# An attention and expert block: expert chunks between score pairs, alternating sum banks, and both norms on GpSimd

### What does this kernel compute?

```python
h = layernorm(x) * (1 + ca) + sa                 # x: 8 items of 512 tokens, 128 wide
q = h in 16 heads of 8
attn = softmax(q @ q.T * 8**-0.5 * m)            # m: 1 where token indices agree mod 8, else a weight
x = x + ga * (attn @ q)
h = layernorm(x) * (1 + cb) + sb
p = softmax(h @ router_w.T + router_b)           # 16 experts
gate = top 6 of p, divided by their sum
x = x + gb * sum_e (h @ expert_w[e]) * gate[:, e]
# sa .. gb: rows of silu(c) @ wmod, one set for each item
```

### What does the change do?

- The body's chunk of a step is put between the step's two score pairs on PE (a second chunk of a step after the sums), and the table of steps with chunks is spread: no step but 2 and 4 has two tail chunks.
- The sums of a head group go to bank 4 or 5 by the group's parity, and their transposes into the same bank; a start of sums waits for the VectorE read of two groups before. The transposes of the norms use bank 4 (the last item's second norm included).
- The moments of the second norm move from step 7 to step 3, its Newton steps on GpSimd from step 8 to step 4, where one run does both norms; the subtract and the multiply of both norms go from VectorE to GpSimd, as two operations of 128x512 each, at step 5 and step 7.
- The gate `ga` is multiplied into the values by GpSimd when it copies them, and the VectorE product by it after the sums is gone.
- The guard row is kept as 128 rows of 128 in place of 16 rows of 512, and is computed at step 11 in place of steps 8 and 9; it is stored with four DMAs for one.
- The router skips the division of the softmax, by which the top 6 are unchanged, and folds its sum into the later divisor.

The core of the diff:

```diff
-    TAIL = {0: 2, 1: 1, 2: 2, 3: 2, 4: 1, 5: 1, 6: 1, 7: 1, 8: 1, 10: 1}
+    TAIL = {0: 1, 1: 1, 2: 2, 3: 1, 4: 2, 5: 1, 6: 1, 7: 1, 8: 1, 9: 1, 10: 1}
     HEAD = {13: 1, 14: 1, 15: 1}
...
-        SUMS, TURN, EXPERT = 4, 5, 6
+        TURN, EXPERT = 5, 6
+        SUM_BANKS = (4, TURN)
+        GUARD_AT = slice(2 * P, 3 * P)
...
             def store_guard(b):
                 apart(sp, guard_done, b + 1)
-                sp.dma_start(guard_scr[b], g_parts[:, :, :]).then_inc(guard_stored, 16)
+                for i in range(NT):
+                    sp.dma_start(guard_scr[b, :, :, i * P:(i + 1) * P],
+                                 g_parts[VW * i:VW * i + HEADS, :, :]).then_inc(guard_stored, 16)
...
+            def both_newton(b, head, prep):                                   # GpSimd
+                if prep:
+                    pool.wait_ge(seeded, b + 2)
+                if head:
+                    pool.wait_ge(seeded2, b)
+                newton(pool, nwt, b + 1, BOTH if prep and head else FIRST if prep else SECOND, rstd_done)
+
+            def centre(dst, k, n, ready, centred_s):
+                apart(pool, rstd_done, ready)
+                pool.tensor_tensor(dst[:, :, :], xt[:, n], mv[:, k, :, 0].unsqueeze(2).to_broadcast([P, NT, D]),
+                                   ALU.subtract).then_inc(centred_s, 1)
+
+            def scale(dst, k, count, centred_s, done):
+                pool.wait_ge(centred_s, count)
+                pool.tensor_tensor(dst[:, :, :], dst[:, :, :], nr[:, 2, k, :].unsqueeze(2).to_broadcast([P, NT, D]),
+                                   ALU.mult).then_inc(done, 1)
+
+            def first_norm(n):
+                apart(pool, vals_done, n * NG)
+                apart(pool, hT_turned, n)
+                centre(xs, 0, n, n + 1, centred)
+                scale(xs, 0, n, centred, xs_done)
+
+            def second_norm(n):
+                apart(pool, h2_turned, n)
+                centre(xs2, 1, n, n + 3, centred2)
+                scale(xs2, 1, n + 1, centred2, xs2_done)
...
                 src = xs[:, :, :].rearrange("p i (h d) -> p i h d", d=HD)[:, :, HG * t:HG * t + HG, :]
-                pool.tensor_copy(vals[:, :, HG * t:HG * t + HG, 0:HD], src).then_inc(vals_done, 1)
+                gate_ = rows(0, b).rearrange("p i (h d) -> p i h d", d=HD)[:, :, HG * t:HG * t + HG, :]
+                pool.tensor_tensor(vals[:, :, HG * t:HG * t + HG, 0:HD], src, gate_, ALU.mult).then_inc(vals_done, 1)
...
                     if s == 0 and not (isinstance(b, int) and b == 0):        # GpSimd's body
                         put_vals(b, NG - 2)
-                    if s == 1 and prep:
-                        newton(pool, nwt, b + 1, nr, seeded, rstd_done)
+                    if s == 2:
+                        put_vals(b, NG - 1)
                     if s == 4:
-                        put_vals(b, NG - 1)
-                    if s == 7 and prep:
+                        both_newton(b, head, prep)
+                    if s == 5 and prep:
+                        first_norm(b + 1)
+                    if s == 7 and head:
+                        second_norm(b - 1)
+                    if s == 8 and prep:
                         squares(b + 1)
-                    if s == 8 and head:
-                        newton(pool, nwt2, b - 1, nr2, seeded2, rstd2_done)
...
                 dve.tensor_tensor(att[:, :, :, :], src[:, :, :, 0:HD],        # VectorE, after the sums
                                   rden[:, :, :].unsqueeze(3).to_broadcast([P, NT, HG, HD]),
                                   ALU.mult).then_inc(att_done, 1)
                 dve.wait_ge(att_done, g + 1)
-                dve.tensor_tensor(att_step[:, :, :], att[:, :, :, :].rearrange("p i h d -> p i (h d)"),
-                                  rows(0, b)[:, :, cols], ALU.mult).then_inc(den_chain, 1)
-                dve.wait_ge(den_chain, 2 * g + 2)
                 apart(dve, based, b + 1)
-                dve.tensor_tensor(xt[:, b, :, cols], xt[:, b, :, cols], att_step[:, :, :],
-                                  ALU.add).then_inc(x2_done, 1)
+                dve.tensor_tensor(xt[:, b, :, cols], xt[:, b, :, cols],
+                                  att[:, :, :, :].rearrange("p i h d -> p i (h d)"), ALU.add).then_inc(x2_done, 1)
...
                         prep_ln(b + 1)                                        # VectorE's body
-                    if s == 5 and prep:
-                        prep_xs(b + 1)
-                    if s == 7 and head:
+                    if s == 3 and head:
                         second_moments(b - 1)
                     if s == 8 and prep:
                         scale_h(b + 1)
-                        guard(b + 1)
                     if s == 9 and prep:
-                        guard_out(b + 1)
                         first_rest(b + 1)
-                    if s == 9 and head:
-                        second_ln(b - 1)
                     if s == 10 and prep:
                         third_parts(b + 1)
                     if s == 11 and prep:
-                        guard_rest(b + 1)
+                        guard(b + 1)
+                        guard_out(b + 1, head)
...
-                    scores(b, t, hh)                                          # TensorE's body
+                    mine = chunks(b, s, tail, head, prep)
+                    scores(b, t, hh, 0)
+                    for n, q in mine[:1]:
+                        experts(n, q)
+                    scores(b, t, hh, 1)
...
-                    first_experts = s in (4, 8, 10)
-                    if first_experts:
-                        chunks(b, s, tail, head, prep)
...
                         sums(g - 1, (t - 1) % NG, NT - 1)
+                    for n, q in mine[1:]:
+                        experts(n, q)
...
-                    if s == 6 and prep:
+                    if s == 7 and prep:
                         pe.wait_ge(att_done, b * NG + 1)
                         prep_turn(b + 1)
-                    if s == 8 and prep:
-                        pe.wait_ge(hT_done, b + 2)
-                        prep_guard(b + 1)
                     if s == 10 and head:
                         pe.wait_ge(att_done, b * NG + 2)
                         h2_turn(b - 1)
-                    if s == 11 and head:
-                        route(b - 1)
-                    if not first_experts:
-                        chunks(b, s, tail, head, prep)
+                    if s == 11:
+                        if head:
+                            pe.wait_ge(h2_done, b)
+                        else:
+                            pe.wait_ge(att_done, b * NG + 2)
+                        if prep:
+                            prep_guard(b + 1)
+                        if head:
+                            route(b - 1)
```

More of the change, by code:

```diff
@@ L244, in adaln_block @@
         xs2_done = sem("xs2_done")
+        centred = sem("centred")
+        centred2 = sem("centred2")
         h2_turned = sem("h2_turned")
@@ L340, in wait_drained, with newton @@
             eng.wait_ge(drain_vec if on else drain_act, count)
-        def newton(eng, chain, n, nrt, seeded_s, done):
-            eng.wait_ge(seeded_s, n + 1)
+        FIRST, SECOND = slice(0, 1), slice(1, 2)
+        BOTH = slice(0, 2)
+        def newton(eng, chain, n, norms, done):
             chain.start(eng, n)
-            y, u = nrt[:, 2, :], nrt[:, 3, :]
+            y, u, half = nr[:, 2, norms, :], nr[:, 3, norms, :], nr[:, 1, norms, :]
             for k in range(3):
                 chain.link(eng.tensor_tensor(u, y, y, ALU.mult))
-                chain.link(eng.tensor_tensor(u, u, nrt[:, 1, :], ALU.mult), alone=True)
+                chain.link(eng.tensor_tensor(u, u, half, ALU.mult), alone=True)
                 chain.link(eng.tensor_scalar(u, u, 1.5, None, ALU.add))
@@ L438, in _ @@
             load(0, 0)
-            sp.wait_ge(guard_stored, 16)
+            sp.wait_ge(guard_stored, 64)
             load_guard(0, 0)
@@ L526, in body @@
                     if s == 10 and prep:
-                        guard_first(b + 1)
                         base(b + 1)
                     if s == 11 and prep:
+                        guard_first(b + 1)
+                    if s == 12 and prep:
                         guard_second(b + 1)
-                    if s == 12 and prep:
                         put_vals(b + 1, 1)
@@ L635, in h_out @@
             def h_out(n):
+                bank = TURN if isinstance(n, int) and n == 0 else SUM_BANKS[0]
                 act.wait_ge(hT_turned, n + 1)
@@ L640, in h_out @@
                 after(act, guard_psum, n)
-                act.activation(h3[:, PLAIN, :], ps[:, TURN, :], ACT.Identity, bias=modT[:, 0, bass.ds(n, 1)],
+                act.activation(h3[:, PLAIN, :], ps[:, bank, :], ACT.Identity, bias=modT[:, 0, bass.ds(n, 1)],
                                scale=modT[:, 1, bass.ds(n, 1)]).then_inc(hT_done, 1)
@@ L666, in h2_out @@
```

(93 more changed lines are left out.)

113 lines of the change are left out of this document (49 added, 64 removed).

### What did one profiled run look like?

The page is one execution under the profiler, slowest core; times in us unless marked ns, Lnnn a source line. Parts: engine busy times, 40 slices in busy tenths (PEclk is TensorE's granted clock), DMA queues, the critical chain, the costliest instruction groups (busy, mean ns, idle before and its releaser), DMA issues.

```text
span 473.7 us, 13057 instructions
## 1 busy us (share of the span) xinstructions
PE 377.3 (80%) x4273; PEld 144.4 (30%) x4273; DVE 333.0 (70%) x935; ACT 318.9 (67%) x434; POOL 230.0 (49%) x350
## 2 busy tenths in 40 slices
PE   2569879889987979697896979697996999894570
PEld 2123323343323323242333323232332333332220
DVE  8612743577668867688568867688677875689897
ACT  1439978998695838675694847685685868855270
POOL 3633370414764364624765265723756174336841
PEclk9989998999997989979996999999998999997975
DMA  2589644462263222533254221533234432000010
GB/s 56 200 179 225 211 108 97 109 207 55 53 201 105 60 56 64 172 89 74 52 154 135 58 69 43 193 88 75 52 111 149 99 75 54 1 2 22 2 28 17
DMA packets 38639, 45.00 MB, mean 95 GB/s; under 512 B 4280, under 2 KB 25552, under 8 KB 38608
## 3 DMA queue, kind: packets, MB, share of 16 engines
q1 hardware_dynamic: 38592, 44.60, 34.8%
q10 hardware_dynamic: 16, 0.00, 0.0%
HBM read 23.22 MB, written 21.36 MB: 94 GB/s over the span
## 4 chain that ended last, share of the span: by engine, by line
DVE 38%; PE 21%; issue 15%; POOL 11%; ACT 8%; DMA 2%; DVEq 2%; SPq 1%; POOLq 1%; ACTq 0%
PE ps L1257 8%; PE ps L1279 6%; ACT probs L690 5%; DVE gated L935 4%; DVE xs L790 4%; PE ps L1242 3%; POOL nr L351 3%; POOL acc L509 3%; DVE xt L950 2%; DVE stats L776 2%; DVE att_step L868 2%; PE ps L1187 2%; DVE ffn_step L949 2%; DVE acc L941 2%; POOL nr L349 1%
## 5 line engine op out<-in xcount | busy, mean ns | idle before, releaser
L690 ACT ACTIVATE probs<-ps 128x1024 f32<-128x1024 f32 x256 | 247.8, 1029 | 74.7 <-PE ps L1246 74.6
L509 POOL TENSOR_TENSOR acc<-acc,gated 128x512 f32<-128x512 f32 x75 | 99.4, 1326 | 144.1 <-DVE gated L935 142.1
L1257 PE MATMUL ps<-probs,vals 128*32 128x512 f32 x1024 | 144.5, 638 | 6.3 <-ACT o_sb L682 3.8
L1279 PE MATMUL ps<-we_parts,h_parts 128*128 128x512 f16 x336 | 90.4, 391 | 15.1 <-DVE gated L935 13.8
L1242 PE MATMUL ps<-qry,keys 64*64 64x256 bf16 (+2 forms) x1536 | 81.1, 291 | 13.0 <-ACT probs L690 6.5
L935 DVE TENSOR_TENSOR gated<-ps,gate_n 128x512 f32<-128x512 f32 x75 | 51.1, 689 | 30.1 <-PE ps L1279 20.8
L1242 PEld LDWEIGHTS ps<-qry,keys 64*64 64x64 bf16 x1536 | 36.5, 109 | 87.4 <-issue 54.9
L1246 PE MATMUL ps<-qry,keys 64*64 64x128 bf16 x1024 | 59.7, 224 | 0.0
L790 DVE TENSOR_SCALAR xs<-xt,mv,nr 128x128 f32 (+1 forms) x64 | 37.0, 637 | 24.4 <-POOL nr L351 16.4
L1279 PEld LDWEIGHTS ps<-we_parts,h_parts 128*128 128x128 f16 x336 | 28.0, 99 | 76.7 <-DVE gated L935 27.4
L1187 PE MATMUL ps<-ident,xs 128*128 128x128 f32 x64 | 12.7, 331 | 27.6 <-DVE att L864 20.6
(11 more groups left out here) (171 smaller groups left out, 477.1 us busy)
## 6 DMA issues: line engine op xcount, KB each, us to landing
qry<-qry_scr SPq DMA_DIRECT2D x64, 192.0 KB
qry_scr<-parts SPq DMA_DIRECT2D x8, 768.0 KB, 3.9
keys<-keys_scr SPq DMA_DIRECT2D x64, 96.0 KB
qry_scr<-parts SPq DMA_DIRECT2D x8, 512.0 KB, 3.1
keys_scr<-parts SPq DMA_DIRECT2D x8, 384.0 KB, 2.6
xt<-in_L_attn_x_dram SPq DMA_DIRECT2D x16, 128.0 KB, 4.5
keys_scr<-parts SPq DMA_DIRECT2D x8, 256.0 KB, 2.3
qry_scr<-parts SPq DMA_DIRECT2D x8, 256.0 KB, 2.2
```

What stands on the lines that cost most here:

```text
L509: pool.tensor_tensor(acc[:, i], acc[:, i], gated[:, (i * (CPT - 1) + cc - 1) % 2], ALU.add).then_inc(added, 1)
L690: act.activation(probs[:, t % 2, 2 * j:2 * j + 2, i, :], ps[:, 2 * j:2 * j + 2, :], ACT.Exp, scale=SCALE).then_inc(expd, 1)
L1257: ins = mm(ps[VW * hh:VW * hh + VW, SUMS, :], vals[:, i, HG * t + hh, :], probs[:, t % 2, hh, i, :], start=(i == 0), stop=(i == NT - 1), s ...
L1279: ins = mm(ps[:, bank, :], h2_parts_of[other(n)][:, hp, i * P:(i + 1) * P], we_parts[:, wp, CE * cc:CE * cc + CE, :], start=(k == 0), stop ...
```

### What were the times without the change?

| what | value |
|---|---|
| median of three runs | 476.11 us (475.7 to 476.28) |
| the profiled execution | 475.46 us, its span 473.7 us, granted clock 0.928 |
| busy PE / DVE / ACT / POOL | 377.3 / 333.0 / 318.9 / 230.0 us |
| share of PE, DVE, ACT, POOL in the span | 80% / 70% / 67% / 49% |
| chain that ended last | DVE 38%, PE 21%, issue 15%, POOL 11%, ACT 8% |

### What was expected?

TensorE was taken to set the pace, busy 43.66 of 52 us, losing mostly two waits. Six items times 5 us saved 30 us, new GpSimd waits cost 6: 476 - 30 + 6 = 452 us, 438 to 468 in eight of ten cases.

### What happened to the run time?

Faster: a run takes 3.9% less time than it did.

The changed kernel took 457.28 us (median of five runs, 455.03 to 457.76) beside 475.7 us for the kernel before on the same chip: ratio 0.9606, 95% interval 0.9583 to 0.963, so 18.4 us less.

What follows compares the result with a forecast made beforehand.

Steps and rivals of the forecast that it cites:

- The early second norm: TensorE's wait before the second norm's transpose: data found ready once moments and Newton steps run earlier, saving 3.5 us per item.
- The expert-bank wait: TensorE's wait for banks VectorE had not read: halved by spread chunks and a lighter VectorE, about 1.5 us per item.
- GpSimd's four operations: Full-row norm operations on GpSimd, near 1.3 us each, at steps 4 to 7: 1 us per item of new waits, 6 us.
- The rival that was to end slower: GpSimd's Newton and norms block delays adds, chunk, scores and exponentials: 8 us per item against 6.6, 484 us; slower 0.08.
- The chunk between the score pairs: Expert chunk between TensorE's score pairs: only in the slower case it waits on GpSimd's adds, holding scores and exponentials.

### Why was the prediction right in its sum and wrong in its steps?

The forecast was 452 us, 438 to 468; measured were 457.28 us. The main cause is the one forecast as the largest term: **the second norm runs early, so TensorE no longer waits for its data before the transpose**. That move alone, made in the kernel before, took it from 475.46 to 457.28 us, 18.2 us, as much as the whole change brought; with the second norm put back late in the changed kernel the time was 471.74 us, 14.5 us more, and the wait was back, 3.0 us per item.

The wait before is named by VectorE's `att`, the division after the sums, and not by the norm. Its timeline shows why (the rows call the norm's output `xs`):

```profile
195.11 3.56 DVE L790 TENSOR_SCALAR xs<-xt,mv,nr 128x128 f32 x4 [2.53 <-POOL nr L351]
...
198.60 0.24 DVE L862 RECIPROCAL rden<-ps 128x16 f32<-128x16 f32 x1
198.88 0.29 DVE L864 TENSOR_TENSOR att<-ps,rden 128x128 f32<-128x128 f32 x1
199.23 0.66 PE L1187 MATMUL ps<-ident,xs 128*128 128x128 f32 x4 [3.67 <-DVE att L864]
```

VectorE stood 2.53 us for GpSimd's late Newton steps, then normalised, and only then came to `att`, which stands behind the norm in its list and which the transpose needs too.

Point by point:

- *The early second norm: 3.5 us in each of six items, 21 us.* The mechanism was right, and so was the price: with this move alone items 2 to 6 got shorter by 3.3 to 3.9 us each. The step that failed is the count. Six items were taken, but only five had the full wait in the kernel before, 3.7 to 3.8 us each; it was 0.9 us in item 1 and 1.3 us in item 7. Item 7, in which no further item is prepared, took 41.8 us before and 42.2 us after (from the last group of one item to that of the next).
- *The expert-bank wait: halved, 1.5 us per item.* Too small. Over the run TensorE's wait for VectorE's gate product (`gated`), which reads the bank, fell from 13.8 to 0.3 us. Of the two reasons given, spread chunks and a lighter VectorE, the first is not needed: with the old table and place of the chunks, and all else of the change, the bank waits were 0.9 us per item, where the early norm alone had 4.5. Whether the lighter VectorE or the alternating sum banks took them away was not separated.
- *GpSimd's four operations: 1 us per item of new waits.* This did not happen. They took 1.07 us each, not 1.3; none of TensorE's waits listed in four items of the loop ended with GpSimd; and with both norms back on VectorE the kernel took 457.19 us, the same. The rival that was to end slower blamed this block, and that cause fell; its other half, a waiting chunk that holds up the scores and exponentials, came true by another cause.
- *The chunk between the score pairs.* The forecast gave this a price only in that rival, as a matter of GpSimd's adds; in its sum the term was left at nothing. This is where the most was lost: with the chunks put back behind the pairs the kernel took 445.95 us, 11.3 us less than the change. 7.2 us of it are the single chunk of step 13, which waits 2.9 us for VectorE's split of the second norm's output and held the second score pair, and so ScalarE, behind it; with that chunk alone moved behind the sums the kernel took 450.1 us. A part of it is the clock: after one such wait the granted clock was 0.50 (1.2 GHz) for 3.4 us and the step took 7.31 us, after the next, equally long, it was not, and the step took 5.98 us. The other 4.1 us came back when the other chunks were moved too. A step without any wait takes 2.43 us with its chunk between the pairs and 2.31 us with it behind them; new waits elsewhere take part of that gain back.
- *The start.* The forecast had no term for it; item 0 ends 3.9 us later (80.5 for 76.6 us). All six kernels of this study with the guard row in 128 rows end item 0 between 80.0 and 80.5 us, and the two with 16 rows at 74.8 and 76.6 us. At the turn from item 0 to item 1 the store of the guard row takes SyncE 0.34 us in one DMA before:

```profile
64.59 0.34 SPq L387 DMA_DIRECT2D guard_scr<-g_parts  x1
...
71.18 0.53 PE L1242 MATMUL ps<-qry,keys 64*64 64x384 bf16 x4 [2.29 <-DMA qry<-guard_scr]
```

and 2.55 us in four DMAs after:

```profile
67.67 2.55 SPq L389 DMA_DIRECT2D guard_scr<-g_parts  x4
...
74.05 0.54 PE L1272 MATMUL ps<-qry,keys 64*64 64x384 bf16 x4 [3.52 <-DMA qry<-guard_scr]
```

These are timelines of the same place in both kernels. TensorE's scores wait 3.52 us for the guard row's load in place of 2.29 us, and at the very first item 5.9 in place of 3.9 us. That the four stores are the cause is argued from these rows and not tested by a run of its own; the six kernels share other parts of the change too.

The sum came out near because errors cancelled, and that is luck. One order of adding the parts gives: early norm 18.2 us; the rest of the change with the old chunks, the later start included, 457.28 - 450.36 = 6.9 us; the new table 4.4 us; the chunks between the pairs -11.3 us. So the gains are 29.5 us where 30 were forecast, but by other parts, and the loss is 11.3 us where 6 were charged, to another cause.

### What carries over to other kernels?

When an engine's list is in order, work put between two parts of a critical pair should not be able to wait: look at what its inputs come from, in that very step, before it is moved there. The wait at the end of a chain (moments, Newton steps, normalising, transpose) was cured here by moving the chain's first links earlier; try such a move alone first, since here it was worth as much as the whole change. A releaser's name can mislead: the engine named may itself have been held by what stands before it in its list. Count the periods that really have the wait, from the pitches in the trace, before multiplying a saving by them.

### What did the runs show of the hardware that was not expected?

VectorE and GpSimd slowed each other where full-row operations of both met. Before, VectorE's 128x512 subtraction `hres` took 668 to 674 ns in all 16 cases; in the full items of the loop GpSimd ran only its small Newton steps (128x4) beside it. After, it took 670 to 1774 ns: of the two in a row in a full item, the first took 0.69 us and the second 1.77 us, while GpSimd's add beside them was stretched from 1.27 to 1.80 us, as this timeline of the kernel after shows:

```profile
189.79 1.80 POOL L545 TENSOR_TENSOR acc<-acc,gated 128x512 f32<-128x512 f32 x1
...
190.37 1.77 DVE L849 TENSOR_TENSOR hres<-h,parts 128x512 f32<-128x512 f32 x1
```

"GPSIMD Engine Reference" of the Trainium skill, section Architecture, says that GpSimd's SBUF read port and write port are shared with VectorE; the rows agree. So an operation's time on one of these engines depends on what the other does at that moment: `hres` and `parts` of the loop, 0.67 to 0.69 us before, averaged 1.23 and 1.22 us between 139 and 347 us after. The norms on GpSimd are not the cause: with them back on VectorE the averages were 1.28 and 1.22 us, and what ran beside the slow ones in both kernels were GpSimd's sums of expert chunks and its products with the gate rows (`vals` and `xt`).
